# Removing the unit-matrix transposes that TensorE runs before and between the first gathered rows

## The diff under test

The two constants and the helper that transposes the unit matrix go, with both places that call it. Waits, transposes of gathered rows and products are as they were.

```diff
-WARM_UP = 50
-WARM_MORE = (5, 12)
...
-            def keep_warm(n):
-                for _ in range(n):
-                    pe.transpose(mm[:, even(NOT1), 0, 0:P], ident[:, :], ident[:, :])
-
...
             pe.wait_ge(ident_made, 2)
-            keep_warm(WARM_UP)
             def first_half_row(bt):
                 pe.wait_ge(rows_in[bt], 16)
                 transpose_half(rows_00[:, bt, :], bt)
 
             for bt in range(2):
                 first_half_row(bt)
-                keep_warm(WARM_MORE[bt])
```

## The computation

```python
e = jnp.stack([tbl_0[ids[:, 0]], ..., tbl_7[ids[:, 7]]], axis=1)
x_not = jnp.take(e, not_idx, axis=1)
t = jnp.tanh(relu(x_not @ Wn1 + bn1) @ Wn2 + bn2)
iv = e.at[:, not_idx, :].set(t)
# pair_fuse: relu(concat(iv[a], iv[b]) @ W1 + b1) @ W2 + b2
z = (and_out.sum(axis=1) + or_out.sum(axis=1) + einsum('bfh,f->bh', iv, remaining)) / count
h = jnp.maximum(concat([z, dense_ctx]) @ W_top1 + b_top1, 0.0)
h = jnp.maximum(h @ W_top2 + b_top2, 0.0)
y = h @ W_top3
```

## Baseline

| what | before |
|---|---|
| median of 3 runs | 534.01 us (533.67 to 534.66) |
| the profiled execution's own time | 533.88 us |
| its span in the profile | 532.1 us |
| TensorE matmul busy | 527.9 us (99%), 2419 instructions |
| VectorE busy | 397.3 us (75%) |
| ScalarE busy | 229.8 us (43%) |
| GpSimd busy | 243.3 us (46%) |
| TensorE on the chain that ended last | 99% |
| of that, the unit-matrix transposes (line 557) | 1.7% |
| all idle time of TensorE before 60 us, by the waits | 1.6 us for the unit matrix, 0.2 us for the second tile's low part |

### Profiler output for the unedited kernel

The page is one execution under the profiler, slowest core; times in us unless marked ns, Lnnn a source line. Parts: engine busy times, 40 slices in busy tenths (PEclk is TensorE's granted clock), DMA queues, the critical chain, the costliest instruction groups (busy, mean ns, idle before and its releaser), DMA issues.

```text
span 532.1 us, 6207 instructions
## 1 busy us (share of the span) xinstructions
PE 527.9 (99%) x2419; PEld 439.8 (83%) x2419; DVE 397.3 (75%) x379; ACT 229.8 (43%) x253; POOL 243.3 (46%) x195
## 2 busy tenths in 40 slices
PE   8999999999999999999999999999999999999998
PEld 8988888888888888888888888888888888888885
DVE  4879799967788797856968886868873894784742
ACT  3546336666366644435364354232223523222422
POOL 5364727158416785581544868754552730000000
PEclk9999999999999999999999999999999999999999
DMA  6997768478496977675644444988975789332200
GB/s 196 357 249 120 148 220 227 99 129 184 138 316 159 210 163 132 130 152 87 179 146 143 149 148 146 323 279 297 315 259 196 246 284 266 123 115 80 80 1 0
DMA packets 38048, 95.64 MB, mean 180 GB/s; under 512 B 4534, under 2 KB 5174, under 8 KB 38018
## 3 DMA queue, kind: packets, MB, share of 16 engines
q0 software_dynamic: 20480, 54.74, 40.8%
q1 hardware_dynamic: 17250, 40.40, 23.5%
q10 hardware_dynamic: 288, 0.09, 0.1%
HBM read 93.12 MB, written 2.10 MB: 179 GB/s over the span
## 4 chain that ended last, share of the span: by engine, by line
PE 99%; ACT 0%; DVE 0%; issue 0%; POOL 0%; POOLq 0%
PE mm L541 32%; PE mm L543 32%; PE mm L542 32%; PE mm L557 2%; PE mm L552 1%; PE mm L728 0%; PE mm L701 0%; DVE x_lo L1015 0%; ACT fld L900 0%; ACT x_hi L802 0%; ACT fld L902 0%; POOL ident L453 0%; POOL ident L451 0%; POOL fld L450 0%; POOLq L453 0%
## 5 line engine op out<-in xcount | busy, mean ns | idle before, releaser
L541 PE MATMUL mm<-x_hi,w_hi 128*128 128x512 f32 (+1 forms) x760 | 293.0, 386 | 0.2 <-DVE x_lo L1015 0.2
L543 PE MATMUL mm<-x_hi,w_lo 128*128 128x512 f32 (+1 forms) x760 | 292.3, 385 | 0.0
L542 PE MATMUL mm<-x_lo,w_hi 128*128 128x512 f32 (+1 forms) x760 | 292.3, 385 | 0.0
L541 PEld LDWEIGHTS mm<-x_hi,w_hi 128*128 128x128 f32 x760 | 142.8, 188 | 29.1 <-issue 1.0
L543 PEld LDWEIGHTS mm<-x_hi,w_lo 128*128 128x128 f32 x760 | 142.7, 188 | 28.6
L542 PEld LDWEIGHTS mm<-x_lo,w_hi 128*128 128x128 f32 x760 | 142.8, 188 | 28.2
L457 POOL DMA_INDIRECT nat<-table,quarter_rows x96 | 131.1, 1365 | 62.8 <-DVE fld L993 36.1
L748 ACT ACTIVATE w_hi<-w_ring 128x1024 fp32r<-128x1024 f32 x69 | 73.1, 1062 | 179.4 <-PE mm L543 172.1
L919 DVE TENSOR_TENSOR w_lo<-w_ring,w_hi 128x1024 fp32r<-128x1024 f32 x69 | 84.0, 1218 | 65.0 <-ACT w_hi L748 64.9
L457 POOL DMA_INDIRECT fld<-table,field_rows_i x32 | 48.5, 1516 | 42.5 <-DVE fld L1129 34.4
L993 DVE STREAM_TRANSPOSE fld<-nat 128x1024 f32<-128x1024 f32 x24 | 51.6, 2151 | 4.5 <-DMA nat<-table,quarter_rows 4.4
(11 more groups left out here) (114 smaller groups left out, 299.3 us busy)
## 6 DMA issues: line engine op xcount, KB each, us to landing
w_ring<-Wa SPq DMA_DIRECT2D x24, 512.0 KB, 4.5
w_ring<-Wo SPq DMA_DIRECT2D x24, 512.0 KB, 4.6
w_ring<-Wn SPq DMA_DIRECT2D x16, 512.0 KB, 4.9
w_sum<-Wn POOLq DMA_DIRECT2D x12, 512.0 KB, 6.0
w_sum<-Wa POOLq DMA_DIRECT2D x12, 512.0 KB, 6.0
w_ring<-Wt SPq DMA_DIRECT2D x5, 512.0 KB, 3.6
w_sum<-Wn SPq DMA_DIRECT2D x4, 512.0 KB, 6.1
w_ring<-Wn POOLq DMA_DIRECT2D x4, 512.0 KB, 9.2
```

The lines of the kernel that those rows point to most:

```text
L541: pe.matmul(bank, wh, xh, start=first, stop=False, skip_group_check=True)
L542: pe.matmul(bank, wh, xl, start=False, stop=False, skip_group_check=True)
L543: return pe.matmul(bank, wl, xh, start=False, stop=last, skip_group_check=True)
```

## Forecast, written ahead of the run

TensorE, busy for 99% of the span, was taken to bound the kernel. A 2.5 us loss from slow products less 1.0 us from an earlier start made it 1.5 us later: 535.5 us, range 534.1 to 536.9 us.

## Measured

Change in run time: +0.24%.

| | before | after |
|---|---|---|
| median | 534.01 us (9 runs, 533.14 to 534.98) | 535.07 us (9 runs, 534.85 to 535.70) |
| ratio, 95% interval | | 1.0024 (1.0015 to 1.0034) |
| profiled execution's own time, its span | 533.88 us, 532.1 us | 535.47 us, 533.7 us |

The kernel became 1.06 us slower by the medians and 1.3 us by the ratio; by the interval it is 0.8 to 1.8 us. The change takes lines out, so the products of lines 541, 542 and 543 are now lines 539, 540 and 541, and the transposes of gathered rows are line 550 in the place of 552.

What follows compares the result with a forecast made beforehand.

Steps and rivals of the forecast that it cites:

- The loss: At the first products: without the unit matrix TensorE's slow stretch falls on them, losing 2.2 to 2.7 us, taken as 2.5 us.
- the slow stretch of 5.4 us: TensorE's slow start from 1.62 to about 7 us, 5.4 us of steady work, claimed to fall on products instead.
- its other bound, 7 to 12: Pace ratio of slow to fast products, about 7 to 12, or half at worst; loss of 2.2 to 2.7 us.
- The head start: Before the first product: second tile's transposes begin at about 9.4 us, first product at 11.8 us, about 1.0 us gained.
- One step: From the first product on: TensorE has no slack, so a moved start or pace reaches the end unchanged.
- the other side that the prediction named: At the start: the slow stretch is short, only the earlier start of 1.0 us remains, 533.0 us.

## Review

### Why the prediction was right

Predicted were 535.5 us (534.1 to 536.9); measured were 535.07 us, in the range and slower as forecast.

**The main cause.** Without the unit-matrix transposes TensorE meets its first products at its slow pace. In the kernel after, 256-column products started every 0.213 us up to about 17.0 us, against 0.12 us before; that cost 2.22 us. The rows were transposed sooner, which gave 0.90 us. The difference, 1.32 us, stood at 1.22 us at the 1801st product, and the medians differ by 1.06 us (interval 0.8 to 1.8 us). With TensorE kept idle in the place of the unit matrix until 9.28 us, so that the rows were not transposed sooner, the first product started at 12.74 us, nearly as before, and ran slow: that kernel took 1.38 us more (interval 0.7 to 2.1 us). A kernel that only made TensorE late, by 12 more transposes at the fast pace, with no slow product, was 0.99 us late at its first product and took 0.71 us more by the medians, 1.1 us by the ratio; with 24 more it was 2.19 us late and took 2.16 us more. So lateness at the start is enough to explain the measured time.

**The pace depends on what TensorE did before.** The prediction read this from one step, a count of 7 and then 12 unit-matrix transposes per us at 7 us, at a granted clock of 1.00 on both sides. The step is there, but both readings are off. The count takes in every instruction that touches a stretch: 7 and 12 per us would make some 70 transposes between 1.62 and 9.69 us, and there were 50. Their starts lie 0.213 us apart up to about 6.9 us and 0.109 us from there, 4.7 and 9.1 per us, so the step is nearly a factor of two. And the 1.00 ahead of the step is a stretch without an entry. Where the trace has a record of the granted clock, its first entry, full speed, falls on the step: at 6.91 us in the kernel before, at 6.25 and 6.02 us with 12 and 24 more transposes, at 6.15 us with the 50 alone (the 5 and 12 behind the first two tiles left out), at 14.15 us with those 17 alone; the other three traces have no entry. The experiments bear the step out: with 30 transposes ahead of the rows the products ran at 0.12 us from 11.37 us on, and with 17 transposes between the first tiles from about 14.1 us on, while with TensorE idle in their place they ran at 0.213 us up to 16.7 us. The slow level is that of a 1.2 GHz clock: 256 columns in 0.213 us are 1.2 columns per ns. The fast one, 256 in 0.119 us, is 2.15 per ns, which only the 2.4 GHz level allows. The Trainium skill, "TensorE: Matmul & The Clock Gate", section "Wait — 56ns, not 53.3ns?", gives the start-to-start time as N / 1.2 GHz while the array is cold and N / 2.4 GHz plus about 2.5 ns once warm. For 256 columns an estimate by that is 213 and 109 ns: the trace agrees for the slow level and shows 10 ns more for the fast one.

**The loss was taken as 2.5 us and was 2.22 us.** The prediction carried the slow stretch of 5.4 us over to the products and took about half of it as lost; its other bound, 7 to 12, rested on the miscount. The stretch was about 5.0 us from the first product, and 0.44 of it is lost (0.213 to 0.119 us), since the fast pace is not quite twice the slow one for these products. That 5.0 us came so near to 5.4 is partly luck: on unit-matrix transposes the slow stretch lasted from 3.1 us (30 of them) to 5.3 us (50), and on products 4.0 us with TensorE idle before them.

**The head start was taken as 1.0 us and was 0.90 us.** The first product started at 11.97 us, with 11.8 us expected: the second tile was transposed at 9.34 us, as expected, but from there it took 2.63 us in the place of 2.4.

**One step is shown on one side only.** The prediction said that whatever moves the start of the first product reaches the end unchanged. For a later start the two delayed kernels bear it out. For an earlier one at the fast pace it did not come true: with 30 transposes in the place of 50, and the others kept, the first product started 1.50 us earlier, and with the 50 alone 0.80 us earlier, and the medians were 533.99 and 533.96 us against 534.10. So the other side that the prediction named, 533.0 us by the head start alone, shows in neither. The traces do not settle why: both are of executions 2.5 and 1.9 us above the median, in which TensorE stood 1.60 and 1.43 us for gathered rows that landed 2.4 us and more later than in the trace of before.

**What stays open.** What takes an earlier start back in an execution of median length is open, as said. The profiled execution of after ended 1.60 us behind, of which about 0.4 us arose near 435 us, at a wait for a low part that VectorE made late. The kernels with 12 and 24 more transposes had a like wait (0.32 and 0.34 us), the one with TensorE idle did not, so the runs do not settle how much of the median it is. One kernel fits the account badly: that with 17 transposes between the tiles was 0.91 us behind after its slow products in its profiled execution, but its median is level with before (interval -0.8 to +0.6 us); it may be that the slow stretch is shorter in other executions of it.

### What to carry to other kernels

When TensorE waits at the start for data that is under way, idle-time work on data that nobody needs can pay: it is the first real products that would otherwise run slow, and a kernel that TensorE bounds from there on hardly gets the time back. Its amount matters less than its presence: here 67, 50, 47 or 17 transposes in all gave the same time within about 0.2%. But what is in the queue when the rows land holds them up, and 12 too many cost about their own length. Before an earlier start is priced, compare when the next transfers landed with when the engine took them, and in more than one execution: the same rows landed 2.7 us before they were taken in one trace here and held TensorE up for 1.43 us in another. And take a pace from the distance between starts, not from a count by stretches.

### What the runs showed of the hardware

- The profile's granted clock reads 1.00 also where the trace has no entry of it, and TensorE ran at the lower level in part of that time. In five of the eight traces the first entry, full speed, marks the step (6.91 us in the kernel before, 14.15 us with 17 transposes between the tiles); three have none, the kernel after among them. The level could be seen throughout in the distance between starts of equal instructions: 0.213 against 0.119 us for 256 columns.
- The slow stretch differs from run to run. Counted from the first unit-matrix transpose at 1.62 us, the pace doubled at about 7 us in the kernel before, between 6 and 6.3 us in the kernels with 62, 74 and the 50 alone, and at about 4.7 us in the kernel with 30. Counted from the first product it lasted 5.0 us in the kernel after and 4.0 us with TensorE idle until 9.28 us. The Trainium skill, "TensorE: Matmul & The Clock Gate", section "Part 1: The HAM clock gate (the 'warmup' mystery)", says that the moment of the transition varies by 500 ns either way from run to run. The traces agree that it varies, and by more: from 3.1 to 5.3 us after the first unit-matrix transpose.
- An idle time of 1.62 us between the transposes and the first product did not bring the slow pace back.
- The unit-matrix transposes alone raised the pace: nothing else ran on TensorE before 7 us in the kernel before, where the distance between starts went from 0.213 to 0.109 us. The Trainium skill, "TensorE: Matmul & The Clock Gate", section "Part 4: PE-mode transpose", says that the full clock does not engage in transpose mode. The trace lists these transposes as matmuls and does not show whether they ran in that mode; the pace doubled with them all the same, and the measurement decides.
